# Two steps' attention scores issued together in the last head pair

**Profiler page.** How to read it: one execution, slowest core, us unless ns; L and a number is a source line. 1 busy time by engine, 2 the same in 40 slices (tenths; PEclk the granted TensorE clock), 3 DMA queues, 4 the chain that set the end, 5 groups by cost and what they waited for, 6 DMA issues and landing times.

```text
span 625.7 us, 14456 instructions; the slowest of 8 cores (622.9 to 625.7 us)
## 1 busy us (share of the span) xinstructions
PE 588.3 (94%) x4744; PEld 262.8 (42%) x4744; DVE 336.4 (54%) x645; ACT 405.0 (65%) x486; POOL 144.8 (23%) x227
## 2 busy tenths in 40 slices
PE   0599999999999999899999999999999999999996
PEld 0244444444444444444444444444444444444443
DVE  2567354535545454455354555668995934656206
ACT  2687678687787778688887894467047546451360
POOL 4000521211210220322213211253420802605200
PEclk9999999999999999999999999999999999999999
DMA  8864852161131331352525314981895501501103
GB/s 182 198 215 148 118 79 69 33 78 29 44 70 31 56 55 34 53 85 56 90 52 77 69 42 139 175 187 23 128 155 85 167 36 15 188 2 68 68 0 135
DMA packets 61559, 55.25 MB, mean 88 GB/s; under 512 B 39472, under 2 KB 49712, under 8 KB 61488
## 3 DMA queue, kind: packets, MB, share of 16 engines
q1 hardware_dynamic: 51840, 38.57, 23.3%
q0 software_dynamic: 9216, 14.68, 18.2%
q10 hardware_dynamic: 432, 1.08, 0.5%
HBM read 44.08 MB, written 8.39 MB: 84 GB/s over the span
## 4 chain that ended last, share of the span: by engine, by line
PE 83%; DMA 5%; DVE 4%; issue 3%; ACT 3%; SPq 1%; POOL 0%; DVEq 0%; ACTq 0%; POOLq 0%
PE psP L293 15%; PE psO L354 13%; PE psS L347 12%; PE psS L457 7%; PE psS L473 6%; PE psP L317 6%; PE psO L465 4%; PE psS L465 4%; PE psP L301 4%; DMA ax<-x 4%; PE psS L301 3%; PE psO L473 2%; PE psO L457 2%; ACT er L559 2%; DMA swp<-qraw 2%
## 5 line engine op out<-in xcount | busy, mean ns | idle before, releaser
L559 ACT ACTIVATE er<-psS 128x1024 bf16<-128x1024 f32 (+1 forms) x288 | 274.1, 977 | 82.6 <-PE psS L347 59.8
L868 POOL TENSOR_SCALAR_AFFINE_SELECT em<-er 128x256 bf16<-128x256 bf16 x128 | 54.8, 446 | 258.3 <-ACT er L559 234.9
L347 PE MATMUL psS<-qt,kt 64*128 64x512 bf16 (+3 forms) x640 | 109.0, 353 | 4.8 <-ACT er L559 1.7
L354 PE MATMUL psO<-vsb,er 128*128 128x65 bf16 x1920 | 107.0, 194 | 3.0 <-DVE aoi L686 3.0
L354 PEld LDWEIGHTS psO<-vsb,er 128*128 128x128 bf16 x1920 | 77.5, 97 | 50.1 <-issue 46.1
L627 DVE CAST qraw<-psP 128x512 bf16<-128x512 f32 x64 | 44.1, 689 | 70.7 <-PE psP L293 70.7
L293 PE MATMUL psP<-h1t,wq 128*128 128x512 bf16 x256 | 73.0, 379 | 0.0
L347 PEld LDWEIGHTS psS<-qt,kt 64*128 64x128 bf16 x640 | 29.0, 93 | 104.3 <-issue 102.1
L293 PE MATMUL psP<-h1t,wk 128*128 128x512 bf16 x256 | 71.0, 379 | 1.1 <-DVE vsb L706 1.0
L895 POOL TENSOR_TENSOR ax<-ax,vtmp 128x512 f32<-128x512 f32 x24 | 40.2, 1707 | 82.2 <-DVE vtmp L823 82.2
L579 ACT ACTIVATE rsb<-psS 128x512 bf16<-128x512 f32 x24 | 14.3, 596 | 59.7 <-PE psS L457 56.7
(11 more groups left out here) (83 smaller groups left out, 662.1 us busy)
## 6 DMA issues: line engine op xcount, KB each, us to landing
ax<-x SPq DMA_DIRECT2D x16, 512.0 KB, 8.1
swp<-qraw SPq DMA_DIRECT2D x256, 32.0 KB, 1.9
out<-ax SPq DMA_DIRECT2D x16, 512.0 KB, 2.9
xri<-x SPq DMA_DIRECT2D x9, 512.0 KB, 5.1
wvsb<-wv POOLq DMA_DIRECT2D x16, 128.0 KB, 7.7
wk<-wk POOLq DMA_DIRECT2D x8, 256.0 KB, 4.9
wq<-wq POOLq DMA_DIRECT2D x8, 256.0 KB, 5.8
wosb<-wo POOLq DMA_DIRECT2D x8, 256.0 KB, 4.7
```

Source lines behind the costliest of these rows:

```text
L347: ins = t.matmul(psS[n % 2][:, 512 * h + c0:512 * h + c0 + 512 - r0], kt[p % 2][64 * h:64 * h + 64, 128 * J:128 * J + 128], qt[p % 2][64 * ...
L354: return t.matmul(psO[:, 512 * h + 65 * b:512 * h + 65 * b + 65], weights, vsb[:, 1040 * J + 130 * p + 64 * h:1040 * J + 130 * p + 64 * h ...
L559: a.activation(er[n % 4][:, :].rearrange("p (a b) -> p a b", a=2)[:, :, 0:w], psS[n % 2][:, :].rearrange("p (a b) -> p a b", a=2)[:, :, 0: ...
L868: g.affine_select(em[d][:, :].rearrange("p (a b) -> p a b", a=2), er[n % 4][:, :].rearrange("p (a b) -> p a b", a=2)[:, :, c0:c0 + 128], [ ...
```

**Starting point.**

| what | value |
|---|---|
| time, median of 3 | 628.71 us (626.8 to 628.84) |
| profiled execution: its time, and span of its slowest core | 627.29 us, 625.7 us |
| PE / ACT / DVE / POOL busy over the span | 588.3 / 405.0 / 336.4 / 144.8 us |
| busy between 410 and 440 us: PE / ACT / DVE / POOL | 29.65 / 21.32 / 24.30 / 14.14 us of 30.00 |
| busy between 440 and 470 us: PE / ACT / DVE / POOL | 30.00 / 7.03 / 27.43 / 10.94 us of 30.00 |
| granted TensorE clock in both stretches | 1.00 |

**Task.**

```python
x = x + attn(layernorm(x))      # q, k, v projections; rope on q and k;
                                # causal softmax(q k^T / 8) v; out @ Wo + bo
x = x + ffn(layernorm(x))       # r = sigmoid(xr W_r^T); k = relu(xk W_k^T)^2; r * (k W_v^T)
# xr, xk mix each row with the row before it
```

**Change tried.**

`BATCHED` is the number of the seventh step (index 6) of the last pair. Up to it nothing changes, except that the two steps before it issue no scores. From it on every second step issues its own scores and those of the step after it, and no scores run ahead any more; the filler always stands before the step's values.

```diff
+BATCHED = SP * (NP - 1) + 6
...
             for n in range(NS):
                 p, ic, k = STEPS[n]
-                if n + 2 < NS:
+                if n + 2 < BATCHED:
                     scores(n + 2)
+                elif n >= BATCHED and n % 2 == 0:
+                    scores(n)
+                    scores(n + 1)
                 if n == SP * 4:
                     t.wait_ge(s_pev, SLOT["v", 15, 1] + 1)
                 if n >= 1 and STEPS[n - 1][2] < 3:
                     masked_values(n - 1)
-                if k == 0:
+                if k == 0 or n >= BATCHED:
                     filler(p, n - SP * p)
                 t.wait_ge(s_exp, n + 1)
                 open_values(n).then_inc(s_pv, 1)
-                if k != 0:
+                if k != 0 and n < BATCHED:
                     filler(p, n - SP * p)
```

**Estimate beforehand.** TensorE was taken to bound the stretch, so what it saves or loses reaches the end. The terms summed as 628.7 - 3.0 + 2.8 = 628.5 us; the prediction was 628.4 us, range 626.0 to 631.0.

**Outcome.** About level: a run takes 0.26% more time than it did.

The change makes the kernel slower by a quarter of a per cent: 629.12 us median after against 627.47 us before over 22 runs of each, a ratio of 1.0026 (95% interval 1.0017 to 1.0035), or 1.6 us. The forecast had been 628.4 us beside 628.71, a gain of 0.3 us.

What follows compares the result with a forecast made beforehand.

Steps and rivals of the forecast that it cites:

- the waits: Last pair, scores no longer running ahead: TensorE waits for normalisations, the projection tile, a mask and the first batched step, together 2.8 us.
- what pairing saves: Last pair, thirty steps made fifteen pairs: fewer changes between 64-row scores and 128-row matmuls, 0.2 us each, 3.0 us saved.
- the division: Third unit's end, on a pair's first step: projection tile added only behind the 1.2 us division, filler wait grows about 0.8.
- the normalisations: A 1.23 us row normalisation between a pair's exponentials makes TensorE wait 0.3 to 0.7 us at three pairs, 1.5 in all.
- five filler matmuls just cover: Each pair: the exponential starts 0.54 us after its scores and takes 1.02; five filler matmuls were to cover it.
- strongest way to the other side: Five-matmul fillers don't quite cover the exponentials, every pair waits another 0.2 us: 631.5 us, slower; chance of slower 0.22.
- a mask 0.3 us late: Last unit: a mask comes 0.3 us late, counted within the added 2.8 us.
- likeliest case of the forecast: Whole kernel: time within 0.3%, chance 0.50, beside 0.28 for faster by over 0.3% and 0.22 for slower.

**Why the prediction was wrong.**

**The main cause.** The change trades 15 round trips between 64-row and 128-row matmuls, worth 3.1 us, against the lead of two steps that the scores had. Without that lead, and with the filler (the output projection's matmuls, a share in each step) ahead of the values, TensorE waits 4.6 us more for ScalarE, VectorE and GpSimd. Measured from the last head pair's second unit (its second block of 512 queries) to the pair's end, TensorE takes 67.4 us instead of 65.9, the same on seven of eight cores. The forecast had the trade right and priced the waits at 2.8 us, which made it a gain of 0.3 us instead of a loss of 1.6. Steps below are the last pair's, 0 to 35; the lead is gone from step 6 on.

**Right: what pairing saves.** The forecast took 0.10 us for each side of a change between score and filler matmuls, 0.2 a pair, 3.0 in all. In the trace after, two steps with six fillers each take 3.73 us where they took 3.92, and over seven pairs the mean saving is 0.21. With the row normalisations, one addition and the masked values moved out of the way of TensorE, pairs against no pairs measured 63.6 against 66.1 us on a core that no DMA held up. The Trainium skill, "TensorEngine Tiling (Array Packing)", Key Properties, says that a change of tiling mode drains TensorE; the 0.10 us on either side agrees with that.

**Right in kind and size: the division and the normalisations.** The projection tile that is freed only behind the third unit's division was priced at 0.8 us more and cost 0.92; with the filler ahead of the values and the lead kept, this wait grew by 0.6 us of 0.85 in all, so most of it belongs to the order, not to the pairs. The three normalisations between a pair's exponentials were priced at 1.5 us, and the three waits there came to 1.7. That is in part luck: at the middle one, 0.52 us, TensorE was held by a late addition of VectorE's, not by the exponential. Moving the normalisations behind the second exponential, and the statistics that go with them, gave 1.1 us back.

**Wrong: "five filler matmuls just cover" the exponential.** This was the step that had no margin. The forecast set 0.54 + 1.02 = 1.56 us for the first exponential of a pair to end against 0.54 + 1.08 = 1.62 for TensorE to finish five fillers, and left out the 0.14 us that pass between an exponential's end and the values that need it (442.06 and 442.20 at the last step). With it the exponential is 0.1 us late. The values start 1.18 us after five fillers began, not 1.08: a tenth at each of several steps, 0.58 us together, where the forecast entered zero. Its strongest way to the other side was this very wait, at 0.2 us in each pair.

**Wrong: a mask 0.3 us late.** It was 0.76 at one step and 0.12 at another. GpSimd can start a mask only behind its exponential, and the step that was late has two masks to make; the lead had hidden both.

**Missing: what the lead did for the other engines.** The forecast followed TensorE's waits one at a time and left the other engines where they were, at a cost of nothing. They moved. GpSimd makes its masks before its other work, so its five bias additions started 2.4 us later in the stretch, and VectorE's own bias addition, 1.2 us when alone, took 3.42 us beside them instead of 2.53. A row shift of 4 columns took 1.57 us instead of 0.16: it first had to wait 0.66 us for a statistic that ScalarE makes behind the exponential of step 28, which no longer ran ahead, and then ended only as GpSimd's last addition ended (431.16 and 431.14). The addition that frees TensorE's projection tile stood behind these: 0.43 us at step 30, and a wait at step 27 that stepped into the place of a late exponential. On seven cores the first matmul of step 30's filler starts about 0.76 us behind GpSimd's end, although they had waited for different things until then; and when the one addition and the masked values alone were moved, GpSimd's additions started 1.0 us earlier and the stretch was 1.0 us shorter on six cores. So the 2.6 us of waits from step 23 to 30 hang together on GpSimd's chain. This is read from the traces: no run moved GpSimd's additions by themselves. The Trainium skill, "SBUF — State Buffer", section "SBUF: two separate sides", has the two engines share one port pair as a lock, for VectorE operations with two inputs in SBUF; the stretched additions and the row shift agree, while the addition with one input in PSUM beside them kept its 0.68 us.

**Also missing: the next floor.** GpSimd's later masks also pushed its 2 MB weight load back by 3.5 us, towards the DMA that transposes the third unit's output. That DMA landed 4.4 to 7.9 us after its issue instead of 2.3 to 3.7, and in the profiled execution it held one core of eight up by 1.35 us, which left its stretch 1.0 us longer than the others'. With the normalisations, the one addition and the masked values all moved, it held up seven cores by 0.9 to 2.3 us and kept the time level with before (ratio 0.9998). With that transpose moved to TensorE as well, the pairs came out ahead: 0.9974 (0.9962 to 0.9987). That the later weight load is what delays the DMA is read from the traces (without pairs both are early, with pairs both are late); the load was not moved by itself, so this link is argued.

**The chances.** The likeliest case of the forecast was a change within 0.3%, at 0.50, and 1.0026 lies there; its direction was the wrong one, because two differences of 3 us were subtracted and one of them was 1.8 us short. That 628.4 us lies only 0.7 from the measured 629.12 is luck: it was counted down from 628.71, and before measured 627.47 over the 22 runs.

**What to carry to other kernels.**

A lead of two steps hides more than the wait that it was made for: before giving it up, list every consumer of the early result on every engine (here the exponential, the masks, and what GpSimd does behind its masks), and give a wait that is "just covered" a tenth or two, not zero. Where several waits lie close together they replace each other: moving one addition and the masked values took 1.7 us of waits away and gave 1.0, moving the normalisations was expected to give 2.1 and gave 1.1, and only taking all of them away at once, down to a DMA that the kernel before had not waited for, showed the 1.6 us that the idea was worth. Look then for the engine whose chain ends where the waits end. With a metric of the slowest core, a DMA that is late on a few cores counts in full.

**What the runs showed of the hardware.**

- The change between 64-row and 128-row matmuls costs about 0.10 us on either side, the same for two scores as for four: two scores of 512 columns, side by side, hold TensorE for 0.32 us, and two such in a row 0.54.
- VectorE's 128x1024 f32 addition of two SBUF tiles took 1.22 us alone and 3.42 us beside GpSimd's additions. A scalar-tensor-tensor of 4 columns took 1.57 us instead of 0.16 and ended within 0.02 us of GpSimd's addition. The 128x512 addition with one PSUM input stayed at 0.68.
- Values that waited for an exponential started about 0.14 us behind its end (the last one ended at 442.06 us, its values started at 442.20).
- An SBUF-to-SBUF DMA transpose of 128x512 bf16 landed 2.3 us after its issue at best, and 4.4 to 7.9 us in the kernel whose 2 MB weight load is issued 3.5 us later in the stretch. That the load is the cause is argued, not shown.
